# Normalised rows turned by DMA from f16 halves that GpSimd makes, in a fused attention and FFN kernel

### Which function is being tuned?

```python
def _layernorm(x, eps=1e-05):
    m, v = jnp.mean(x, -1, keepdims=True), jnp.var(x, -1, keepdims=True)
    return (x - m) / jnp.sqrt(v + eps)

# x (4, 1024, 256), w_qkv (256, 6144), w_out (2048, 256), w1 and w2 (704, 256), w3 (256, 704), all f32
n = _layernorm(x)
q, k, v = heads(n @ w_qkv)                       # 16 heads of 128 each
x = x + (softmax(q @ k.T / 128 ** 0.5) @ v).reshape(b, s, 2048) @ w_out
n = _layernorm(x)
x = x + bitlinear(sigmoid(bitlinear(n, w1)) * bitlinear(n, w2), w3)
# bitlinear(n, w) = n @ clip(round(w / (mean|w| + 1e-8)), -1, 1).T
```

### Which lines change?

GpSimd multiplies a normalised tile by one into an f16 high half and subtracts that half for the low one (`rows_high`, `rows_low`); SyncE's queue issues two DMA transposes per tile into `xnT` (`turn_rows`). The factor of 64, which the evictions applied, goes into the last Newton step. TensorE's transposes and VectorE's two evictions per tile are gone, and waits on `tile_in`, which counts the landed transposes, take the place of those on `tile_lo`. The halves lie where `sum_spread` lay, which moves to `xn`.

```diff
+        xn_hl = stage[:, 6144 - 8 * P:6144 - 4 * P].bitcast(F16).rearrange("p (c a d) -> p c a d", c=2, a=2)
+        sum_spread = xn[:, :, :].rearrange("p c d -> p (c d)")
...
+            def turn_rows(it, norms):
+                tiles = norm_tiles(it, norms)
+                places = [sp.compute_val(tile * P) for _, tile in tiles]
+                for half, ready in ((HI, tile_hi), (LO, tile_lo)):
+                    for (c, _), place in zip(tiles, places):
+                        if norms[1] and half == HI and c == tiles[0][0]:
+                            sp.wait_ge(v_done, BODY * it + 2)
+                        sp.wait_ge(ready, it + 1)
+                        sp.dma_start_transpose(out=xnT[:, half, :, bass.ds(place, P)],
+                                               in_=xn_hl[:, c, half, :]).then_inc(tile_in, 16)
...
                         turn_low((r + 1) % 2, i)
+                        if r == BODY - 1 and i == 1:
+                            turn_rows(it, norms)
...
+            def rows_high(it, tiles, norms, first):
+                one = rl[:, CT:CT + 1].broadcast_to([P, D])
+                gp.wait_ge(tile_out, it + 1)
+                if not first:
+                    gp.wait_ge(tile_in, turned_by(it, norms))
+                for c, _ in tiles:
+                    last = nc.gpsimd.tensor_tensor(xn_hl[:, c, HI, :], xn[:, c, :], one, ALU.mult)
+                last.then_inc(tile_hi, 1)
+
+            def rows_low(it, tiles):
+                gp.wait_ge(tile_hi, it + 1)
+                for c, _ in tiles:
+                    last = nc.gpsimd.tensor_tensor(xn_hl[:, c, LO, :], xn[:, c, :], xn_hl[:, c, HI, :], ALU.subtract)
+                last.then_inc(tile_lo, 1)
...
                             low(i, 4 * g + 4 + i, 16 * g + 16)
+                        if r == 2 and i == 3:
+                            rows_high(it, tiles, norms, first)
+                        if r == 3 and i == 0:
+                            rows_low(it, tiles)
...
+                            if r == 1 and not first:
+                                pe.wait_ge(tile_in, turned_by(it, norms))
...
-                            if r == TURN_R + 1:
-                                pe.wait_ge(tile_lo, it + 1)
-                            elif not (first and r == 0):
+                            if not (first and r == 0):
                                 pe.wait_ge(v_lo, g + 2)
...
-                            if r == TURN_R:
-                                pe.wait_ge(tile_out, it + 1)
-                                if has_v(r, last):
-                                    pe.wait_ge(v_lo, g + 3)
-                                else:
-                                    pe.wait_ge(acc_a, g - 1)
-                                for j, (c, _) in enumerate(tiles):
-                                    for k in range(KD):
-                                        tr = nc.tensor.transpose(bank_a(r)[:, (j * KD + k) * P:(j * KD + k + 1) * P],
-                                                                 xn[:, c, k * P:(k + 1) * P], ident[:, :])
-                                tr.then_inc(tile_turned, 1)
...
-                            last = newton_tile(c, (m - 5) % 3)
+                            last = newton_tile(c, (m - 5) % 3, X_SCALE if m == TILE_STEPS - 1 else None)
...
+                        if m == TILE_STEPS and not first:
+                            dve.wait_ge(tile_lo, it)
                         last = tile_apply(xn[:, c, :], c, tile)
...
-                        if i == 1 and r == TURN_R + 1:
-                            turned_low()
...
-                        if i == 0 and r == TURN_R + 1:
-                            turned_high()
```

More of the change, by code:

```diff
@@ L117, in layer @@
         spread = stage[:, 6144 - 4 * P:6144]
-        sum_spread = stage[:, 6144 - 8 * P:6144 - 5 * P]
+        xn_hl = stage[:, 6144 - 8 * P:6144 - 4 * P].bitcast(F16).rearrange("p (c a d) -> p c a d", c=2, a=2)
+        sum_spread = xn[:, :, :].rearrange("p c d -> p (c d)")
         pf = prob[:, :, :].rearrange("p b c -> p (b c)")
@@ L167, in layer @@
         tile_step = sem("tile_step")
-        tile_out, tile_turned, tile_hi, tile_lo = sem("tile_out"), sem("tile_turned"), sem("tile_hi"), sem("tile_lo")
+        tile_out, tile_hi, tile_lo = sem("tile_out"), sem("tile_hi"), sem("tile_lo")
+        tile_in = sem("tile_in")
         xt_done, xt_hi, xt_lo = sem("xt_done"), sem("xt_hi"), sem("xt_lo")
@@ L242, in has_v, with turned_by @@
             return not last or r < 2
+        def turned_by(it, norms):
+            if norms[0]:
+                return 2 * 16 * it + (2 * 16 * (it - TB) if norms[1] else 0)
+            return 2 * 16 * (it + TILES - AHEAD - TB)
         TILE_STEPS = 5 + 3 * NEWTON
-        TURN_R = 2
         def bank_a(r):
@@ L367, in body @@
                             sp.wait_ge(sum_out, 16)
+                            sp.wait_ge(tile_lo, it)
                             values_in(sums, 3, sum_in, sum_spread)
@@ L422, in body @@
                 for r in range(BODY):
-                    g = BODY * it + r
+                    g, tiles = BODY * it + r, norm_tiles(it, norms)
                     for i in range(CT):
@@ L535, in body @@
                     x_same, x_next = batch_of(it) * S, batch_of(it + 1) * S
-                    tiles = norm_tiles(it, norms)
                     for i in range(CT):
@@ L589, in body @@
                                     pe.wait_ge(kq_lo, 2 * g + 8)
-                                elif r == TURN_R + 1:
-                                    pe.wait_ge(tile_lo, it + 1)
                                 else:
@@ L631, in _ @@
             pe.wait_ge(ffn_w, 2)
+            pe.wait_ge(tile_in, turned_by(2 * TB, (True, True)))
             pe.wait_ge(s_exp, 4 * CHUNKS)
@@ L643, in ffn @@
             def ffn(j, first):
+                if not first:
+                    pe.wait_ge(tile_in, turned_by(BODIES, (False, True)))
                 for s in range(2):
@@ L826, in ffn @@
                         turned(len(first_banks) + i + 1, bank, i // KD, i % KD, TB, (B - 1) * S)
+            act.wait_ge(tile_in, turned_by(BODIES, (False, True)))
             ffn_loop(act, ffn)
@@ L846, in root_guess, with newton_tile @@
                 return nc.vector.tensor_scalar(y, y, -1.0, ROOT_GUESS, ALU.mult, ALU.add)
-            def newton_tile(c, part):
+            def newton_tile(c, part, times=None):
                 a, y, t = ln_a[:, c:c + 1], ln_y[:, c:c + 1], ln_t[:, c:c + 1]
@@ L854, in newton_tile @@
                     return nc.vector.tensor_scalar(t, t, a, 1.5, ALU.mult, ALU.add)
-                return nc.vector.tensor_scalar(y, y, t, None, ALU.mult)
+                return nc.vector.tensor_scalar(y, y, t, times, ALU.mult, *([ALU.mult] if times else []))
             def newton(z, part):
@@ L1128, in norm_step @@
                         dve.wait_ge(tile_step, TILE_STEPS * it + 1)
[L1130 to L1144, removed]
                 for r in range(BODY):
@@ L1279, in ffn @@
                             y_add(s, pair)
+            dve.wait_ge(tile_in, turned_by(BODIES, (False, True)))
             ffn_loop(dve, ffn)
```

### What did one profiled run look like?

One profiled execution on the slowest core, in us unless ns is written; L12 is line 12 of the kernel. 1 busy time (PEld: TensorE's weight loads), 2 busy tenths in 40 slices (PEclk: granted clock), 3 DMA queues, 4 the chain that ended last, 5 costly groups with the idle time before them and its releaser, 6 DMA issues.

```text
span 2206.9 us, 46722 instructions
## 1 busy us (share of the span) xinstructions
PE 2139.3 (97%) x13120; PEld 1155.8 (52%) x13120; DVE 1821.7 (83%) x4045; ACT 1595.9 (72%) x2293; POOL 1105.4 (50%) x527
## 2 busy tenths in 40 slices
PE   4899999999999999999999999999999999999799
PEld 2455555555555555555555555555555555555365
DVE  5688888888888888988888889888888888888876
ACT  2677777777777777777777777777777777777444
POOL 2655555555555555555555555555555555555200
PEclk9999999999999999999999999999999999999999
DMA  5898887887887778777877777878877878787411
GB/s 122 174 156 159 154 158 149 156 158 157 154 151 152 156 147 157 154 157 148 155 152 154 149 155 155 158 146 156 157 156 151 157 156 159 149 156 154 79 39 38
DMA packets 1172040, 322.89 MB, mean 146 GB/s; under 512 B 1095264, under 2 KB 1171360, under 8 KB 1172000
## 3 DMA queue, kind: packets, MB, share of 16 engines
q1 hardware_dynamic: 1172000, 322.40, 75.3%
HBM read 49.55 MB, written 4.26 MB: 24 GB/s over the span
## 4 chain that ended last, share of the span: by engine, by line
PE 80%; DVE 13%; issue 4%; DMA 1%; SPq 1%; POOL 1%; ACT 0%; DVEq 0%; ACTq 0%; POOLq 0%
PE s_ps L473 25%; PE o_ps L489 25%; PE u_ps L451 13%; PE u_ps L463 7%; DVE mx L1048 5%; PE u_ps L501 3%; PE o_ps L501 3%; PE s_ps L622 3%; DVE acc L1073 1%; PE o_ps L666 1%; PE u_ps L666 1%; DVE cst L928 1%; DVE v L1029 1%; DVE qT L1024 1%; PE u_ps L606 1%
## 5 line engine op out<-in xcount | busy, mean ns | idle before, releaser
L407 POOL TENSOR_TENSOR p_hl<-prob,p_hl 128x1024 f16<-128x1024 f32 x512 | 1091.2, 2131 | 939.8 <-ACT p_hl L713 921.8
L704 ACT ACTIVATE prob<-s_ps,nbias,cst 128x1024 f32<-128x1024 f32 x512 | 616.9, 1205 | 455.1 <-DVE nbias L1050 454.9
L1048 DVE TENSOR_REDUCE mx<-s_ps 128x1 f32<-128x1024 f32 x512 | 625.7, 1222 | 257.7 <-PE s_ps L473 250.4
L473 PE MATMUL s_ps<-kT,qT 128*128 128x512 f16 x3072 | 748.7, 380 | 9.0 <-ACT prob L704 8.9
L489 PE MATMUL o_ps<-pT,v 128*128 128x512 f16 x3072 | 748.8, 380 | 8.4 <-DMA pT<-p_hl 8.4
L713 ACT CAST p_hl<-prob 128x1024 f16<-128x1024 f32 x512 | 535.4, 1046 | 44.1
L489 PEld LDWEIGHTS o_ps<-pT,v 128*128 128x128 f16 x3072 | 300.9, 98 | 373.5 <-issue 14.1
L473 PEld LDWEIGHTS s_ps<-kT,qT 128*128 128x128 f16 x3072 | 295.5, 98 | 316.5 <-ACT prob L704 7.5
L451 PE MATMUL u_ps<-xnT,w_hl 128*128 (+1 forms) x1518 | 370.2, 380 | 7.2 <-DVE kT L1024 4.5
L451 PEld LDWEIGHTS u_ps<-xnT,w_hl 128*128 128x128 f16 x1518 | 147.2, 98 | 189.2 <-issue 7.8
L463 PEld LDWEIGHTS u_ps<-w_hl,xnT 128*128 (+1 forms) x3048 | 180.8, 98 | 30.0
(11 more groups left out here) (106 smaller groups left out, 1568.8 us busy)
## 6 DMA issues: line engine op xcount, KB each, us to landing
w_raw<-w_qkv SPq DMA_DIRECT2D x132, 192.0 KB, 2.7
pT<-p_hl SPq DMA_TRANSPOSE x1024, 3.1
wo_raw<-w_out SPq DMA_DIRECT2D x64, 128.0 KB, 2.7
stage<-rows SPq DMA_DIRECT2D x64, 128.0 KB, 3.6
out<-acc SPq DMA_DIRECT2D x8, 512.0 KB, 2.9
acc<-x SPq DMA_DIRECT2D x1, 2944.0 KB, 13.8
acc<-x SPq DMA_DIRECT2D x1, 1152.0 KB, 8.9
rows<-cst SPq DMA_DIRECT2D x64, 1.0 KB, 3.2
```

What stands on the lines that cost most here:

```text
L407: nc.gpsimd.tensor_tensor(p_hl[:, i, LO, :], prob[:, i, :], p_hl[:, i, HI, :], ALU.subtract).then_inc(p_lo, 1)
L473: last = nc.tensor.matmul(s_ps[i % 2][:, half * CH:(half + 1) * CH], qT[:, par, a, c * CH + i * P:c * CH + (i + 1) * P], kT[:, par, b, hal ...
L704: nc.scalar.activation(prob[:, i, :], s_ps[i % 2][:, :], ACT.Exp, bias=nbias[:, c:c + 1], scale=col(EXP_SC + head_par), accum_out=rsum[:, ...
L1048: nc.vector.reduce_max(mx[:, c:c + 1], s_ps[i % 2][:, :], X).then_inc(s_max, 1)
```

### What were the times without the change?

| what | value |
|---|---|
| time, median of 3 runs | 2209.7 us (2208.91 to 2209.74) |
| the profiled execution | 2208.71 us, its span 2206.9 us |
| busy in the span | PE 2139.3 us (97%), DVE 1821.7 (83%), ACT 1595.9 (72%), POOL 1105.4 (50%) |
| chain of waits, share of the span | PE 80%, DVE 13%, issue 4% |
| GpSimd's subtraction of a 128x1024 tile, mean | 2131 ns, 512 times |
| DMA transposes of the probabilities | 1024, median 3.1 us from issue to landing |
| share of the 16 DMA engines that their queue takes | 75.3% |

### Did it help?

The kernel needs nearly the same time, 0.44% less.

| | before | after |
|---|---|---|
| time, median (range) | 2209.3 us (2206.75 to 2209.74, 6 runs) | 2199.22 us (2197.44 to 2199.53, 6 runs) |
| span of the profiled execution | 2206.9 us | 2195.6 us |
| ratio of the times | 1 | 0.9956, 95% interval 0.9945 to 0.9968 |

A forecast was written before the change was run, and what follows sets the result against it. TensorE was taken to bound the loop; 16.5 us from 16 bodies with two tiles and 3.5 us from the other 16 made 20 us saved, with nothing for VectorE. Forecast 2190 us, range 2184 to 2202.

The forecast's parts named there:

- the sum: Whole kernel: 16.5 + 3.5 = 20 us of TensorE time saved, nothing added for VectorE, giving 2190 us.
- TensorE bounds the loop, so its transposes come off the time: Loop: TensorE is busy 598.69 of 600 us, so dropped work shortens the time unless a wait replaces it.
- 20 us for them: TensorE's transposes in the loop: about 1.03 us in each of 16 bodies, 0.22 us in the other 16.
- Nothing for VectorE's evictions: VectorE in the loop: loses two evictions of 0.37 us per tile; no gain added, as TensorE doesn't wait for it.
- GpSimd's work fits between its subtractions: GpSimd in the loop: two added operations per tile, estimated 0.53 us each, fit because it is busy half the time.
- Four of a quarter of the size should take 1.2 us: SyncE's queue: four row transposes, scaled from 1.23 us for one of 128x1024, take 1.2 us, at most 5 us.
- are wanted two steps (about 8 us) after the last of them is issued, so I expect them in time: Turned probabilities behind the row transposes: wanted about 8 us after the last issue, so no wait was expected.
- The rival that the prediction named: SyncE's queue and DMA engines: late probabilities cost 40 us of waits against 20 saved, 2230 us; chance of slower 0.06.
- The likeliest case: Whole kernel: probabilities arrive in time and the time is 2190 us; chance 0.88 of faster by over 0.2%.

### Why was the prediction right in direction and half wrong in size?

The main cause of the measured outcome: TensorE bounds the loop, and its transposes of the normalised rows took 18 us of it. SyncE's queue, which got the work, is held 1.17 to 1.27 us by each transpose, from 128x128 to 128x1024 alike, and in the 15 of the 32 loop bodies with two tiles to normalise, four in a row made the probabilities behind them late enough to cost 7 to 8 of those 18 us. The measured 2199.2 us lies within the 2184 to 2202 us that were given, but by the width of that range: the sum, 2190 us, held no term for this wait.

- **TensorE bounds the loop, so its transposes come off the time: right.** With these transposes alone left out of the kernel before, it took 2190.9 us against 2208.8, 17.9 us less.
- **20 us for them: nearly right.** The trace gives 0.98 us in each of 15 bodies with two tiles (14.7 us) and 0.22 us in those with one (some 3.3 us), 18 in all. The sum had counted 1.03 us for sixteen bodies, by the mean of the waits in them; one of the sixteen is the first body, and leaving the transposes out alone did not shorten that one.
- **Nothing for VectorE's evictions: right.** Taking them away as well gives no more: the changed kernel, which has no evictions, took 2190.5 us with the row transposes left out, against the 2190.9 of the kernel before with its evictions kept and TensorE's transposes left out.
- **GpSimd's work fits between its subtractions: right.** An operation of 256 columns takes 0.74 or 0.68 us rather than the estimated 0.53, and costs nothing that shows: in that run at 2190.5 us the split was still made.
- **"Four of a quarter of the size should take 1.2 us": this step failed.** This is the time that the issues of the row transposes hold SyncE's queue, and it was scaled by bytes. In the trace of the changed kernel an issue of 128x256 takes a median of 1.17 us, one of 128x1024 1.24, and with a needless transpose of 128x128 added behind each, one of that size takes 1.23. With the queue's own steps in between four of 128x256 hold it for 5.1 us, about the 5 us named as the most.
- **The turned probabilities "are wanted two steps (about 8 us) after the last of them is issued, so I expect them in time": this failed with it.** The distance was right, but it was counted from the issue as if the half were issued when it is ready and landed at once. From the end of ScalarE's cast of the last high half of a chunk to the matmul that wants it there are 7.7 us, and a median of 3.3 us of them goes to issue and landing. That leaves 4.4 us for lateness, and behind four issues this half is issued 4.2 us late on average, and 4.9 in the worst body. So TensorE stands on the edge behind each body with two tiles, at that wait and at those that the backlog reaches in the next stage: some bodies lose almost nothing, some over 1 us, 7.0 us together. With one transpose of 128x512 per tile in place of two of 128x256, the same bytes, the lateness there is 1.7 us on average, no body of the loop lasts longer for it, and the kernel took 2190.8 us: 8.4 us under the 2199.2 of the change. With twice the issues the half comes 9.3 us late on average, 4.9 over what is left; TensorE's waits there are 5.0 us in most bodies, and the kernel took 2313.0 us.
- **The rival that the prediction named was the right mechanism, and wrong in size:** that the row transposes keep SyncE's queue busy and the probabilities behind them come late was priced as 40 us of waits; it came, with 7 to 8 us. Of the DMA engines, named beside the queue there, nothing shows as a limit: with the same bytes in half the issues the loss went. The likeliest case had no wait at all.

In the Trainium skill, "DMA: Bandwidth & Descriptors", section "Issuing engines are not separate DMA queues", the sequencer's time to initiate a DMA is called "usually small relative to the DMA itself". The trace disagrees for these transposes: of the 2.3 us from issue to landing of one of 128x256, its issue takes 1.17. In the Trainium skill, "VectorE: DVE Perf Modes", section "The three transpose paths", one 128x128 tile of bf16 takes 390 ns on TensorE and 1309 ns by DMA. The traces rank the two paths the same way, with 273 ns for an f32 tile on TensorE in the kernel before, and for one f16 tile by DMA 1.23 us on the queue and 2.4 us from issue to landing.

What stays open: the loss in the loop is 7.0 us by the traces, and the medians of the changed kernel and of the one with one transpose per tile differ by 8.4. The two traced executions differ by 5.7, and the traced one of the changed kernel was the fastest of its six, 1.6 to 2.1 us under the others; where the others spent that is not on record. Apart from the loop, the stretch from the last score tile to the end takes 148.2 to 148.3 us in the three kernels that turn the rows by DMA, with two, four or eight issues for two tiles, and 146.8 to 146.9 in the three that do not. So these 1.4 us go with the row transposes, but not with their number. The whole 1.4 us lie in its first 20.8 us, where TensorE's granted clock is a mean of 0.75 after the change; before it, the same work took 19.4 us at 0.91. Why the clock is lower there was not tested.

### What carries over to other kernels?

Price a small DMA transpose first by the time that its issue holds the queue, and, at sizes like those here (128x128 to 128x1024), count issues, not bytes: work taken from the bounding engine is given back if it stands in a queue ahead of what that engine waits for. The slack of a transfer is the distance from producer to consumer less issue and landing; compare the lateness with that remainder. One transpose for both halves of a tile, in place of two, was worth 8.4 us here.

### What did the runs show of the hardware?

The issue of a DMA transpose between SBUF places took SyncE's queue a median of 1.23 us for 128x128 f16, 1.17 for 128x256, 1.19 for 128x512 and 1.23 to 1.27 for 128x1024. With twice the issues, a wait of 4.98 us in the middle of the loop was followed by a mean granted clock of TensorE of 0.60 over the next 7 us, with matmuls of 1.46 us for six stretched to 2.72; in the changed kernel the waits in the loop, 0.15 to 0.97 us, left it at 1.00. In the changed kernel the chain of waits gave GpSimd 37% of the span, yet with GpSimd's new work kept and the four issues on SyncE's queue left out the kernel took 8.8 us less.
